# Replicas of C for a selective scan: a one-hot product on TensorE and a ScalarE copy in place of small DMAs

## The diff under test

TensorE multiplies Ct by the one-hot matrix `sel[:, m, :]`, the one that already serves B, into one of the two shared PSUM banks, and ScalarE copies the bank to the replica's tile in SBUF. The four products and copies of a unit are new small jobs of the plan, the first six steps ahead of its use; SyncE issues no transfer for C any more, and GpSimd waits for the copy in place of the DMA.

```diff
--- before.py
+++ after.py
@@ -146,6 +146,12 @@
                 steps(b, v + b, (9, 12, 5, 5)[b], (0, "conv_add"))
         if v - 2 >= BATCH:
             steps(v - 2, v, 3, *ffn)
+        for m in range(M):
+            spread = ((0, f"C_spread{m}"), (1, f"C_copy{m}"))
+            if v == 0:
+                steps(0, *((-1, 14), (0, 0), (0, 2), (0, 6))[m], *spread)
+            else:
+                steps(v, *divmod(P_DIM * v + M * m - 6, P_DIM), *spread)
         if v + 2 < UNITS:
             steps(v + 2, v, 14, *front_in)
     steps(UNITS - 1, UNITS, 0, *last_post)
@@ -201,7 +207,7 @@
 
 SHARED_FILLS = {"ln1_center": ["m1"], "ln1_var": ["v1"], "in_proj_x": ["xi"], "in_proj_z": ["z"], "x_proj_dt": ["dt"],
                 "x_proj_B": ["B"],
-                "x_proj_C": ["C"], "out_proj": ["o"], "ln2_var": ["v2"], "ln3_center": ["m3"], "ln3_var": ["v3"],
+                "x_proj_C": ["C"], "C_spread0": ["c0"], "C_spread1": ["c1"], "C_spread2": ["c2"], "C_spread3": ["c3"], "out_proj": ["o"], "ln2_var": ["v2"], "ln3_center": ["m3"], "ln3_var": ["v3"],
                 "conv": ["cv"], "ffn_route": ["w"], "ffn_col": ["wc"], "ffn_rank_sum": ["rank"],
                 "ffn_up": ["up0", "up1"], "ffn_down": ["y"]}
 
@@ -374,7 +380,6 @@
 
         s_dtrep = [sem(f"s_dtrep{i}") for i in range(RP)]
         s_dxrep = [sem(f"s_dxrep{i}") for i in range(RQ)]
-        s_crep = [sem(f"s_crep{i}") for i in range(RW)]
         s_brep = sem("s_brep")
         s_decay = sem("s_decay")
         s_drive = sem("s_drive")
@@ -463,29 +468,14 @@
                 part = dtx[32 * g:32 * g + 32, v % 2, :]
                 sp_.dma_start(dx_rep[k % RQ], part.unsqueeze(1).to_broadcast([32, NL, SEQ])).then_inc(s_dxrep[k % RQ], 16)
 
-            def spread_C(k):
-                v, m = divmod(k, M)
-                evacuated(sp_, "C", v)
-                if k < RW:
-                    sp_.wait_ge(s_field, 12 if k == 0 else 14)
-                else:
-                    sp_.wait_ge(s_hc, G * (k - RW + 1))
-                part = Ct[32 * m:32 * m + 32, v % 2, :]
-                for l in range(PL):
-                    sp_.dma_start(c_rep[k % RW][32 * l:32 * l + 32, :], part).then_inc(s_crep[k % RW], 16)
-
             for v in range(UNITS):
                 k = G * v
                 for g in (0, 1):
                     spread_dt(k + g)
                     spread_dtx(k + g)
-                spread_C(k)
-                spread_C(k + 1)
                 for g in (2, 3):
                     spread_dt(k + g)
                     spread_dtx(k + g)
-                spread_C(k + 2)
-                spread_C(k + 3)
             for b in range(BATCH):
                 if b < BATCH - 1:
                     sp_.wait_ge(S["out"], b + 1)
@@ -596,6 +586,10 @@
                     fill("B", v, 128, [(w128c(D_ + "_xp_B"), xi[:, v % 3, :])])
                 elif name == "x_proj_C":
                     fill("C", v, 128, [(w128c(D_ + "_xp_C"), xi[:, v % 3, :])])
+                elif name[:-1] == "C_spread":
+                    m = int(name[-1])
+                    evacuated(pe, "C", v)
+                    fill(f"c{m}", v, 128, [(sel[:, m, :], Ct[:, v % 2, :])])
                 elif name == "out_proj":
                     if v == 0:
                         pe.wait_ge(S["outwc"], 1)
@@ -1022,8 +1016,17 @@
                 elif name == "C_out":
                     ps, ev = read("C", v)
                     if v >= 2:
-                        ac.wait_ge(s_hc, P_DIM * (v - 1))
+                        evacuated(ac, "c3", v - 2)
                     act(Ct[:, v % 2, :], ps[:, :], ACT.Identity, bias=w128c(D_ + "_xp_bC")).then_inc(ev, 1)
+                elif name[:-1] == "C_copy":
+                    m = int(name[-1])
+                    k = M * v + m
+                    ps, ev = read(f"c{m}", v)
+                    if k < RW:
+                        ac.wait_ge(s_field, 12 if k == 0 else TILES)
+                    else:
+                        ac.wait_ge(s_hc, G * (k - RW + 1))
+                    act(c_rep[k % RW], ps[:, :], ACT.Copy).then_inc(ev, 1)
                 elif name == "conv_out":
                     ps, ev = read("cv", v)
                     act(hacc[:, b, :], ps[0:D, :], ACT.Copy).then_inc(ev, 1)
@@ -1175,7 +1178,7 @@
                 if c == 0:
                     po.wait_ge(s_field, TILES - 2)
                 if g == 0:
-                    po.wait_ge(s_crep[k % RW], 16 * PL * (k // RW + 1))
+                    evacuated(po, f"c{m}", v)
                 po.wait_ge(s_state, c + 1)
                 if c >= RH:
                     po.wait_ge(s_ysum, c - RH + 1)
```

## What the kernel has to compute

```python
proj = xi @ xp_w.T + xp_b
dt = softplus(proj[..., :DI] + dt_b)                 # DI = 128 = 8 heads x 16 channels p
Bm = proj[..., DI:DI + H*N].reshape(B, L, H, N)      # N = 16 states
Cm = proj[..., DI + H*N:].reshape(B, L, H, N)
def step(h, t):                                      # over the 512 positions
    xt, dtt, Bt, Ct = t
    dA = exp(dtt[..., None] * A)
    h = h * dA + dtt[..., None] * Bt[:, :, None, :] * xt[..., None]
    y = einsum('bhpn,bhn->bhp', h, Ct)
    return h, y
```

## Baseline

| | |
|---|---|
| time, median of 3 (lowest to highest) | 479.28 us (478.5 to 480.33) |
| profiled execution: its time / span of the profile | 479.62 / 477.8 us |
| VectorE (DVE) busy | 393.4 us, 82% |
| TensorE matmul (PE) busy | 329.9 us, 69% |
| ScalarE (ACT) busy | 307.1 us, 64% |
| GpSimd (POOL) busy | 224.8 us, 47% |
| DMA moved, of it C's replicas (128 transfers of 64 KB) | 29.79 MB, 8.4 MB |
| chain of waits that ended last, by engine | DVE 49%, issue 14%, PE 11%, DMA 7%, SPq 7%, ACT 7%, POOL 4% |

### Profiler output for the unedited kernel

One profiled execution on the slowest core, in us unless ns is written; L12 is line 12 of the kernel. 1 busy time (PEld: TensorE's weight loads), 2 busy tenths in 40 slices (PEclk: granted clock), 3 DMA queues, 4 the chain that ended last, 5 costly groups with the idle time before them and its releaser, 6 DMA issues.

```text
span 477.8 us, 3720 instructions
## 1 busy us (share of the span) xinstructions
PE 329.9 (69%) x865; PEld 88.8 (19%) x866; DVE 393.4 (82%) x521; ACT 307.1 (64%) x420; POOL 224.8 (47%) x183
## 2 busy tenths in 40 slices
PE   1968169939629969578559669657587577573884
PEld 1422123203102212112102112111112111110121
DVE  4999999997035697699898997988999997998644
ACT  1699918979783577575856757877657527326153
POOL 3000000010040399389497596696797755755510
PEclk9989569977878979889979979888978969876799
DMA  8100000000051606517437246156066065100000
GB/s 274 51 0 0 1 0 1 0 0 1 0 100 35 129 10 132 124 28 147 91 60 147 58 93 144 30 114 140 11 132 132 5 131 108 33 0 0 12 1 22
DMA packets 16502, 29.79 MB, mean 62 GB/s; under 512 B 3232, under 2 KB 3232, under 8 KB 16224
## 3 DMA queue, kind: packets, MB, share of 16 engines
q1 hardware_dynamic: 16480, 29.55, 28.9%
HBM read 3.85 MB, written 0.52 MB: 9 GB/s over the span
## 4 chain that ended last, share of the span: by engine, by line
DVE 49%; issue 14%; PE 11%; DMA 7%; SPq 7%; ACT 7%; POOL 4%; DVEq 0%; POOLq 0%; ACTq 0%
DVE turn L869 19%; DVE turn L888 6%; DVE turn L862 5%; PE bank L671 5%; DVE env L879 5%; DMA amps<-turn 4%; SPq L475 4%; PE bank L565 4%; DVE turn L896 4%; POOL env L1182 2%; PE bank L659 2%; DVE tie L836 2%; DMA ids_sb<-ids 2%; SPq L453 1%; DVE hot L835 1%
## 5 line engine op out<-in xcount | busy, mean ns | idle before, releaser
L869 DVE TENSOR_TENSOR_SCAN turn<-bank,turn 128x512 f32<-128x512 f32 x128 | 154.5, 1207 | 0.9 <-ACT bank L1079 0.9
L1079 ACT ACTIVATE bank<-xd,neg_A 128x512 f32<-128x512 f32 x128 | 86.5, 685 | 85.5 <-DVE turn L869 84.0
L1182 POOL TENSOR_TENSOR env<-turn,env 128x512 f32<-128x512 f32 x64 | 80.7, 1268 | 22.0 <-DVE turn L869 14.7
L671 PE MATMUL bank<-env,amps 128*64 128x512 f32 x128 | 63.1, 653 | 29.0 <-DVE env L879 16.0
L862 DVE TENSOR_TENSOR turn<-bank,amps 128x512 f32<-128x512 f32 x96 | 64.0, 667 | 19.8 <-DMA amps<-turn 15.6
L1182 POOL TENSOR_TENSOR turn<-turn,amps 128x512 f32<-128x512 f32 x32 | 40.6, 1268 | 68.1 <-DVE turn L869 53.6
L659 PE MATMUL bank<-env,const_sb 128*32 128x512 f32 x128 | 40.8, 756 | 24.5 <-POOL env L1182 24.4
L879 DVE TENSOR_TENSOR env<-env,turn 128x2048 f32<-128x2048 f32 x16 | 35.6, 2284 | 23.5 <-ACT turn L964 23.5
L648 PE MATMUL bank<-hid,const_sb 128*128 128x512 f32 x64 | 42.8, 760 | 14.1 <-DVE turn L862 14.1
L1141 POOL TENSOR_TENSOR xn<-hot,first_split 64x512 f32<-64x512 f32 x4 | 5.0, 1260 | 95.4 <-ACT first_split L992 95.4
L659 PE MATMUL bank<-turn,const_sb 128*32 128x512 f32 x128 | 36.9, 658 | 16.2 <-POOL turn L1182 11.3
(11 more groups left out here) (152 smaller groups left out, 468.6 us busy)
## 6 DMA issues: line engine op xcount, KB each, us to landing
xd<-turn SPq DMA_DIRECT2D x32, 256.0 KB, 4.0
amps<-turn SPq DMA_DIRECT2D x24, 256.0 KB, 5.0
env<-hid SPq DMA_DIRECT2D x96, 64.0 KB, 2.0
amps<-hid SPq DMA_DIRECT2D x32, 64.0 KB, 2.5
first_rest<-turn SPq DMA_DIRECT2D x8, 256.0 KB, 4.9
ids_sb<-ids SPq DMA_DIRECT2D x1, 1024.0 KB, 7.3
pos_sb<-pos SPq DMA_DIRECT2D x1, 1024.0 KB, 12.2
w_sb<-w SPq DMA_DIRECT2D x1, 750.0 KB, 10.0
```

Source lines behind the costliest of these rows:

```text
L671: last = mm(field_ps[b % 2][0:D, :], amps[:, j, s, :], env[:, j % RE, s, :], start=t == 0 and s == 0, stop=t == ST - 1 and s == SCALES - 1)
L869: v_.tensor_tensor_scan(state[c % RS], decay[c % RD][:, :], drive[c % RC], 0.0, ALU.mult, ALU.add).then_inc(s_state, 1)
L1079: act(decay[c % RD][:, :], dt_rep[k % RP], ACT.Exp, scale=neg_A[:, v // BATCH, p:p + 1]).then_inc(s_decay, 1)
L1182: tt(hc[c % RH], state[c % RS], c_rep[k % RW], ALU.mult).then_inc(s_hc, 1)
```

## Forecast, written ahead of the run

The prediction took VectorE, a product and a scan per step, to set the pace in the scan units. From 479.3 us it took 12 us of recovered waits and added 1 us for the additions: 468 us, range 457 to 479.

## Timing with the edit

The kernel now needs 4.0% more time.

The changed kernel takes 499.35 us (median of 4; 495.97 to 500.4) against 479.8 us, a ratio of 1.040 with a 95% interval of 1.034 to 1.045: 19.6 us slower.

A forecast was written before the change was run, and what follows sets the result against it.

The forecast's parts named there:

- The gain: At each unit's first steps: C transfers in SyncE's queue delay dt·x replicas; removal returns up to 22.6 us, 12 taken.
- ScalarE's table loads and SiLUs would eat half of each boundary's gain: At the boundary into unit 4, table loads and SiLUs delay the third scan's decay: 1.1 of 2.8 us returns; half overall.
- The additions cost 1 us: 32 TensorE products (36 us), 32 ScalarE copies (21 us), spread over eight units' idle time: 1 us charged, opening and boundaries.
- The way to the other side: Two shared PSUM banks, in-order streams: copies awaiting products delay decays, 26 us against 22.6 recovered; 483 us, chance of slower 0.11.

## Looking back

### Why the prediction was wrong

It forecast 468 us, with a range of 457 to 479; measured were 499.35 us against 479.8.

**Main cause.** The new products landed in places where they put neighbours into one PSUM bank. The four of a unit (one direction of one sequence, 16 steps; m = 0 to 3 are its groups of states) share two banks, in strict rotation, with all other small products. The one for m = 1 was put between the products of the two SiLUs at a unit's beginning, so that these fell into one bank: TensorE could make the second only when ScalarE had read the first, and ScalarE then waited for it, 13.1 us in 150 to 420 us. The decay behind came late: from 190 to 420 us VectorE's scan waited 12.3 us for decays where it had waited 0.4. In the first unit, from 150 to 190 us, it waited 11.8 us more, but not all of that is the banks': 6.6 us of such waits are there too when the transfers of C are left out and nothing is put in their place. The product for m = 2 fell into the bank of dt, and its wait for dt's eviction and its own 1.0 us came ahead of the sums over the states that VectorE's gate reads (the gate is the elementwise step that finishes a unit, in VectorE's stream among the next unit's scans). The gate waited 18.5 us for these sums, before 0.2. With the product for m = 1 moved one place ahead in its slot the kernel took 484.78 us; with that for m = 2 moved two steps later as well 472.26 us, 27.1 us less than the changed kernel, with every product and copy kept. The Trainium skill, "Perfetto Trace Analysis", section "Matmuls", advises that independent matmul groups rotate through different PSUM banks so that the eviction of one overlaps the next group's matmuls; the trace agrees: at the boundary into unit 4, with both SiLUs' products in one bank, TensorE waited 2.24 us for the first SiLU and ScalarE then 2.23 us for the product.

**The gain (right in its mechanism).** The prediction said that the small C transfers in SyncE's queue held up the replicas of dt·x, 22.6 us of VectorE's waits, and that about half, 12 us, would come back. Left out with nothing in their place, the kernel took 465.45 us, 14.1 us less than before, and these waits fell to 0.8 us. In the changed kernel they are gone too.

**ScalarE's table loads and SiLUs would eat half of each boundary's gain (wrong; that the size came near was luck).** The prediction took the boundary into unit 4, where it let 1.1 of 2.8 us come back, and so halved the whole gain to 12 us. Without any replicas of C that boundary gave nearly all of it: the times from scan to scan, from the last of unit 3 to the third of unit 4, shrink from 3.4, 2.8 and 1.7 us to 1.7, 1.7 and 1.8. From 190 to 420 us, over all the boundaries, the scan waited only 0.9 us for decays. What was lost again was lost in the first unit: its scan waited 6.6 us for decays between 150 and 190 us, where it had waited 0.6, and 3.8 of these came at its third scan, behind ScalarE's wait of 12.2 us for the last sums of the token embedding, and not behind a SiLU (1.7 us more came behind the SiLUs there).

**The additions cost 1 us (the step that failed).** The prediction charged 1 us for all 32 products and 32 copies, as both engines have idle time in a unit. The charge was made from busy time: 1.12 us a product and 0.67 us a copy. Against the kernel without any replicas, the changed one is 33.9 us slower (499.35 - 465.45). Of this 27.1 us came back by reordering, and 6.8 us remain for the work and what other waits it brings. Cutting the products and copies to 32 of 512 columns, in the unchanged order, took away about two thirds of their busy time and gave back only 9.8 us (489.56 us). An idle share says how much work fits, not which bank it takes and who then waits for it.

**The way to the other side (right in its sign, by another mechanism).** The prediction's case for a slower kernel named the two shared banks and the in-order streams, with copies that wait for their products and hold up the decays: 0.8 us for each of 32 copies, 483 us, which is 16 us short. The new copies waited 5.0 us in all between 150 and 420 us; what waited was the neighbours: the second SiLU's product, the sums, and behind them decay and gate.

The 6.8 us that remain are not explained in full. Between 150 and 420 us VectorE's scan waits 11.0 us for decays with the reordered replicas and 7.5 without any, and its product 5.0 us for B's replica where it waits 3.3. Most of the 6.8 us fall in the first two units: unit 0 lasts 37.5 us against 34.9 and unit 1 33.8 against 31.4, while units 2 and 3 last 30.9 us each with the reordered replicas and 30.95 without any.

### What to carry to other kernels

A new job in a strict rotation of two buffers moves every job behind it to the other buffer: list who shares a buffer with whom before and after, and check for each pair whether the reader of the first has run by the time the second is due. Put work that nobody awaits soon behind what the bottleneck engine awaits, on the producer's stream as well. When a cheap addition costs far more than its busy time, shrink its work at the same order, and reorder it at the same work; the two runs tell load from order.

### What the runs showed of the hardware

At one boundary the wait on the bank also slowed TensorE. Stretches of the changed kernel at the boundary into unit 4 (start:end, length, busy time and count of PE, PEld, DVE, ACT, POOL, then the granted clock, DMA share, GB/s):

```profile
301.00:303.00 2.00, 0.00 (x0) 0.00 (x0) 2.00 (x3) 1.97 (x3) 1.55 (x2) 0.99 0.00 0
303.00:305.00 2.00, 1.81 (x2) 0.50 (x2) 2.00 (x3) 0.05 (x1) 1.50 (x2) 0.50 0.02 4
305.00:307.00 2.00, 2.00 (x6) 0.46 (x6) 0.98 (x2) 1.71 (x2) 1.35 (x2) 0.66 0.00 0
307.00:309.00 2.00, 1.71 (x4) 0.40 (x3) 1.00 (x1) 1.99 (x4) 0.00 (x0) 1.00 0.00 0
```

TensorE stood idle in the first and was granted half its clock, 1.2 GHz, in the second, so that the second SiLU's product took 2.04 us; after more work the clock was back at 1.00 in the last. In the kernel with both jobs moved the granted clock was 1.00 there, 2.4 GHz, and the same product took 1.02 us. Here the wait was paid a second time, in the product that ended it. The Trainium skill, "TensorE: Matmul & The Clock Gate", section "What's actually happening", describes a clock gate that throttles an idle array and releases it on activity; the four rows agree.

It is not so at every boundary. In the changed kernel the same product took 1.10 us at the boundaries into units 1 and 2, after waits of 1.32 and 1.34 us, and 2.05 us into units 5 and 6, after 3.93 and 3.88 us. In the kernel with both jobs moved it still waited 1.40 us into unit 6, for the copy of C in its bank, and took 2.04 us there.
